# Degrees, node update and node input merged into one unrolled block over pairs of tiles

### What does this kernel compute?

```python
h = relu(layernorm(x))                                    # 3125 nodes, 256 wide
gate = sigmoid(silu(edge_attr @ W1 + b1) @ W2 + b2)       # 53125 edges
aggr = segment_sum(gate * h[src], dst)
x = x + h + silu(concatenate([h, aggr]) @ U1 + c1) @ U2 + c2      # node update
h = relu(layernorm(x))
y = silu(h @ W_in.T + b_in)                               # node input
inv_deg = 1 / max(in_degree, 1)
out = term = y
for i in range(1, 7):                                     # diffusion
    term = segment_sum(term[src], dst) * inv_deg / i
    out = out + term
x = x + out @ W_out.T + b_out
```

### What does the change do?

The three blocks become one, `node_stage`, written out over 13 pairs of tiles in 20 steps. In step s, TensorE turns pair s, multiplies pair s-1 by U1, adds up pair s-2 with U2, turns the normalised pair s-5 and multiplies pair s-6 by W_in; the SiLU and the split of y of pair s-7 come in the same step. The products with U1 take 250 columns at a time instead of 125. The variance is taken for two pairs at a time, so Sqrt and Silu alternate on ScalarE seven times. The bias c2 is added by GpSimd to x1 and no longer by a matmul, the tiles are turned straight from h and sums, the factor 1/1024 goes into U1, and ScalarE's SiLU replaces the sigmoid and VectorE's product. The weights are loaded at the end of `edge_messages`' queue. The gather of the patch ids (step 3), their turning (steps 7 to 9) and the keys (step 10) lie between the pairs. The buffer `attrs` of the sorting path becomes a view of `acc`.

```diff
+            sp.dma_start(t.u1[:, :, :], U1.rearrange("(m p) n -> p m n", p=128)).then_inc(t.w_node, 16)
+            sp.dma_start(t.u2[:, :, :], U2.rearrange("(m p) n -> p m n", p=128)).then_inc(t.w_node, 16)
...
+PAIRS = [tuple(range(n, min(n + 2, NT))) for n in range(0, NT, 2)]
+NP = len(PAIRS)
+GROUPS = [tuple(range(p, min(p + 2, NP))) for p in range(0, NP, 2)]
+
+
+def node_stage(nc, t, y_dram, ids_dram):
...
+        psV = pb("psV", [128, 2, D])
+        psT2 = pb("psT2", [128, 512])
+        psY = pb("psY", [128, 2, D])
+        psX = pb("psX", [128, 512])
...
+        UP, DOWN, LN, TURN2, IN, OUT = 1, 2, 4, 5, 6, 7
...
+        STEPS = NP + OUT
...
+        group_at = lambda s: [g for g in range(len(GROUPS)) if s == GROUPS[g][-1] + (LN - 1)]
...
+            for s in range(STEPS):
+                if s < NP:
+                    pool.tensor_tensor(t.x1[:, tiles(s), :], t.x1[:, tiles(s), :], t.h[:, tiles(s), :], ALU.add).then_inc(base_set, 1)
+                    pool.wait_ge(base_set, s + 1)
+                    pool.tensor_tensor(t.x1[:, tiles(s), :], t.x1[:, tiles(s), :],
+                                       c2_all[0:P, :].rearrange("p (o d) -> p o d", o=1).to_broadcast([P, len(PAIRS[s]), D]), ALU.add
+                                       ).then_inc(base_ready, 1)
+                if s == 3:
+                    pool.wait_ge(rows_ready, 1)
+                    for u in range(2 * PC):
+                        pool.indirect_dma_start(out=raw[:, u, :], out_offset=None, in_=ids_dram[u // PC].rearrange("(n o) -> n o", o=1),
+                                                in_offset=bass.IndirectOffsetOnAxis(ap=t.patch_row[0:P, u % PC:u % PC + 1].bitcast(U32), axis=0)
+                                                ).then_inc(raw_in, 16)
+                p = s - OUT
+                if p >= 0:
+                    pool.wait_ge(rest_ready, p + 1)
+                    pool.tensor_scalar(t.term[0][:, tiles(p), D:2 * D], rest[:, 0:len(PAIRS[p]), :], LOW, None, ALU.mult).then_inc(low_ready, 1)
...
+            for s in range(STEPS):
+                if s < NP:
+                    for n in PAIRS[s]:
+                        if n > 1:
+                            pe.wait_ge(copied, n - 1)
+                        for m in range(4):
+                            of = t.h[:, n, m * 128:(m + 1) * 128] if m < 2 else t.sums[:, n, (m - 2) * 128:(m - 1) * 128]
+                            last = nc.tensor.transpose(psT[:, n % 2, m * P:(m + 1) * P], of, t.ident[0:P, 0:P])
+                        last.then_inc(turned_, 1)
+                p = s - TURN2
+                if 0 <= p < NP:
+                    pe.wait_ge(h2_ready, p + 1)
+                    if p > 0:
+                        pe.wait_ge(copied2, p)
...
+                    last.then_inc(turned2, 1)
+                p = s - UP
...
+                    pe.wait_ge(copied, PAIRS[p][-1] + 1)
+                    if p > 1:
+                        pe.wait_ge(hid_ready, p - 1)
...
+                        for m in range(4):
+                            last = nc.tensor.matmul(psU[:, p % 2, o * 2 * P:o * 2 * P + wide(p)], u1[:, m, o * 128:(o + 1) * 128],
+                                                    catT[:, p % 2, m, 0:wide(p)], start=(m == 0), stop=(m == 3))
+                    last.then_inc(up_done, 1)
+                if s == 1:
+                    pe.wait_ge(squared, 1)
...
+                        last = nc.tensor.matmul(to[:, 0:b - a], t.ones[0:P, :], split[:, a:b], start=True, stop=True)
+                    last.then_inc(summed, 1)
+                if s == 3:
+                    pe.wait_ge(starts_ready, 1)
...
+                    last.then_inc(rows_set, 1)
+                p = s - DOWN
+                if 0 <= p < NP:
+                    pe.wait_ge(hid_ready, p + 1)
+                    if p > 0:
+                        pe.wait_ge(x1_ready, p)
...
+                    last.then_inc(down_done, 1)
+                if 0 <= s - ROUND_AT < len(rounds):
+                    r = s - ROUND_AT
+                    pe.wait_ge(raw_floats, 1)
...
+                p = s - IN
+                if 0 <= p < NP:
...
+                    pe.wait_ge(copied2, p + 1)
+                    if p > 0:
+                        pe.wait_ge(act_ready, p)
...
+                    last.then_inc(in_done, 1)
...
+            for s in range(STEPS):
+                p = s - OUT
+                if p >= 0:
+                    act.wait_ge(in_done, p + 1)
...
+                    nc.scalar.activation(sg[:, 0:len(PAIRS[p]), :], psY[0:P, 0:len(PAIRS[p]), :], ACT.Silu).then_inc(act_ready, 1)
+                if s < NP:
+                    for i, n in enumerate(PAIRS[s]):
+                        act.wait_ge(turned_, n + 1)
...
+                p = s - UP
+                if 0 <= p < NP:
+                    act.wait_ge(up_done, p + 1)
+                    if p > 1:
+                        act.wait_ge(down_done, p - 1)
+                    for o in range(2):
+                        last = nc.scalar.activation(hid[:, p % 2, o, 0:wide(p)], psU[:, p % 2, o * 2 * P:o * 2 * P + wide(p)], ACT.Silu,
+                                                    bias=c1c[:, o:o + 1])
+                    last.then_inc(hid_ready, 1)
+                if s == 2:
+                    act.wait_ge(norm_set, 1)
+                    nc.scalar.activation(big[:, 1:2], big[:, 0:1], ACT.Sqrt).then_inc(norm_set, 1)
+                for g in group_at(s):
+                    act.wait_ge(var_ready, g + 1)
+                    nc.scalar.activation(rstd[:, group_tiles(g)], nmr[:, group_tiles(g)], ACT.Sqrt).then_inc(std_ready, 1)
+                    act.wait_ge(norm_ready, g + 1)
...
+                        last.then_inc(h2_ready, 1)
+                p = s - OUT
+                if p >= 0:
+                    act.wait_ge(acc_ready, p + 1)
+                    nc.scalar.copy(t.term[0][:, tiles(p), 0:D], t.acc[:, tiles(p), :]).then_inc(high_ready, 1)
...
+            dve.wait_ge(t.w_node, 16 * NODE_LOADS)
+            v.tensor_scalar(u1[:, 2:4, :], u1[:, 2:4, :], 1.0 / MSG_SCALE, None, ALU.mult).then_inc(scaled_u, 1)
...
+            def keys():
+                source, local = ids[:, 0:PATCHES], ids[:, PATCHES:2 * PATCHES]
+                dve.wait_ge(raw_placed, len(rounds))
...
+            for s in range(STEPS):
+                p = s - OUT
+                if p >= 0:
+                    at, n = tiles(p), len(PAIRS[p])
+                    dve.wait_ge(act_ready, p + 1)
+                    v.tensor_scalar(t.acc[:, at, :], sg[:, 0:n, :], t.scale[0:P, 0:1], None, ALU.mult).then_inc(acc_ready, 1)
...
+                    dve.wait_ge(base_ready, p + 1)
+                    dve.wait_ge(down_done, p + 1)
+                    v.tensor_tensor(t.x1[:, at, :], t.x1[:, at, :], psV[0:P, 0:len(PAIRS[p]), :], ALU.add).then_inc(x1_ready, 1)
...
+                for g in group_at(s):
+                    at = group_tiles(g)
+                    for n in range(at.start, at.stop):
+                        last = v.bn_aggr(mv[:, n, :], moments[:, n, :])
+                    link(last)
...
+                    v.reciprocal(nmr[:, at], var[:, at]).then_inc(var_ready, 1)
+                    dve.wait_ge(std_ready, g + 1)
+                    v.scalar_tensor_tensor(out=nmr[:, at], in0=mv[:, at, 0], scalar=-1.0, in1=rstd[:, at],
+                                           op0=ALU.mult, op1=ALU.mult).then_inc(norm_ready, 1)
...
+                p = s - TURN2
+                if 0 <= p < NP:
+                    dve.wait_ge(turned2, p + 1)
+                    if p > 1:
+                        dve.wait_ge(in_done, p - 1)
+                    v.tensor_copy(hT[:, p % 2, :, 0:wide(p)], psT2[:, 0:4 * P].rearrange("p (m c) -> p m c", m=2)[:, :, 0:wide(p)]
+                                  ).then_inc(copied2, 1)
+                if s == 3:
+                    dve.wait_ge(rows_set, 1)
+                    v.tensor_copy(t.patch_row[0:P, :], psX[0:P, 0:PC]).then_inc(rows_ready, 1)
+                    bound()
+                if s == 4:
+                    degrees()
+                if s == ROUND_AT - 1:
+                    dve.wait_ge(raw_in, 16 * 2 * PC)
+                    v.tensor_copy(raw_f[:, :, :], raw[:, :, :]).then_inc(raw_floats, 1)
+                if 0 <= s - ROUND_AT < len(rounds):
+                    place_round(s - ROUND_AT)
+                if s == ROUND_AT + len(rounds):
+                    keys()
...
-            edge_messages(nc, t, h_dram, attr, in_order[2])
-            t.moments = nodes.enter_context(nc.sbuf_tensor("moments", [P, NT, 6], FP32))
-            degrees(nc, t)
-            node_update(nc, t, U1, c1, U2, c2)
-            node_input(nc, t, y_dram, ids_dram, Win, bin_)
+            edge_messages(nc, t, h_dram, attr, in_order[2], U1, c1, U2, c2, Win, bin_)
+            node_stage(nc, t, y_dram, ids_dram)
```

More of the change, by code:

```diff
@@ L54 @@
 PC = PATCHES // P
+NODE_LOADS = 7
 MAGIC = 1.5 * 2.0 ** 23
@@ L749, in node_update @@
```

(217 more changed lines are left out.)

225 lines of the change are left out of this document (82 added, 143 removed).

### What did one profiled run look like?

The page is one execution under the profiler, slowest core; times in us unless marked ns, Lnnn a source line. Parts: engine busy times, 40 slices in busy tenths (PEclk is TensorE's granted clock), DMA queues, the critical chain, the costliest instruction groups (busy, mean ns, idle before and its releaser), DMA issues. The chain is left out here.

```text
span 1898.9 us, 31989 instructions
## 1 busy us (share of the span) xinstructions
PE 1743.3 (92%) x9175; PEld 1100.0 (58%) x9175; DVE 925.9 (49%) x1882; ACT 888.3 (47%) x1821; POOL 578.0 (30%) x540
## 2 busy tenths in 40 slices
PE   2699999999999994975599999999999999999988
PEld 1477777777777773764356665444444444444445
DVE  6377777777777776333466664222222222221121
ACT  2488888888888881323256664222222222220011
POOL 3577777777777752113200000000000000000000
PEclk8699999999999996996789999999999999999989
DMA  6444444444444420001100000000000000000002
GB/s 153 115 114 114 111 114 112 113 113 114 111 113 112 113 79 17 1 10 40 40 1 1 1 1 1 1 1 0 1 1 1 0 1 1 0 1 1 1 7 68
DMA packets 101836, 90.06 MB, mean 47 GB/s; under 512 B 72512, under 2 KB 87432, under 8 KB 101750
## 3 DMA queue, kind: packets, MB, share of 16 engines
q0 software_dynamic: 22304, 58.80, 10.9%
q1 hardware_dynamic: 78582, 29.34, 6.3%
q10 hardware_dynamic: 874, 0.95, 0.2%
HBM read 79.42 MB, written 10.03 MB: 47 GB/s over the span
## 5 line engine op out<-in xcount | busy, mean ns | idle before, releaser
L1180 PE MATMUL ps_term<-term,counts 125*128 125x512 f16 x3750 | 880.0, 382 | 0.0
L1180 PEld LDWEIGHTS ps_term<-term,counts 125*128 125x128 fp8e4 x3750 | 367.6, 98 | 443.6 <-issue 1.4
L579 POOL DMA_INDIRECT hg<-h_nodes,src_of x440 | 502.3, 1142 | 146.3 <-issue 133.5
L604 PE MATMUL psG<-w,hid 128*128 128x256 f32 x1760 | 427.9, 386 | 0.0
L604 PEld LDWEIGHTS psG<-w,hid 128*128 128x128 f32 x1760 | 317.6, 190 | 72.2 <-ACT psG L649 34.1
L1279 DVE SCALAR_TENSOR_TENSOR val<-ps_term,inv_deg,low_sum 125x256 f32<-125x256 f32 x150 | 72.6, 484 | 500.9 <-ACT low_sum L1232 500.9
L1232 ACT ACTIVATE low_sum<-ps_term,inv_deg 125x256 f32<-125x256 f32 x150 | 71.0, 473 | 392.0 <-PE ps_term L1180 392.0
L698 DVE TENSOR_TENSOR sums<-sums,psA 125x257 f32 x440 | 184.9, 420 | 47.8 <-DVE sums L698 46.5
L1190 PE MATMUL ps_count<-hot_key,hot_part 128*128 128x125 f16 x625 | 168.4, 277 | 16.0 <-DVE hot_key L1271 14.7
L725 DVE SCALAR_TENSOR_TENSOR msg<-gate,hg 128x1024 f32<-128x1024 f32 x110 | 134.8, 1225 | 88.3 <-ACT gate L680 88.3
L680 ACT ACTIVATE gate<-psG 128x512 f32<-128x512 f32 x220 | 131.2, 597 | 47.9 <-PE psG L604 47.9
(11 more groups left out here) (231 smaller groups left out, 1320.5 us busy)
## 6 DMA issues: line engine op xcount, KB each, us to landing
attr_tile<-in_edge_attr SPq DMA_DIRECT2D x440, 32.0 KB
hg<-h_nodes,src_of POOLq DMA_INDIRECT x440, 2.8
x<-in_x SPq DMA_DIRECT2D x5, 560.0 KB
h_nodes<-h SPq DMA_DIRECT2D x5, 560.0 KB
y_nodes<-acc SPq DMA_DIRECT2D x5, 560.0 KB
out<-x SPq DMA_DIRECT2D x5, 560.0 KB
u<-in_L_gnn_U SPq DMA_DIRECT2D x1, 512.0 KB
x<-in_x SPq DMA_DIRECT2D x5, 65.0 KB
```

What stands on the lines that cost most here:

```text
L579: pool.indirect_dma_start(out=hg[:, n % DEEP, j % NW, :], out_offset=None, in_=h_dram[:, :], in_offset=bass.IndirectOffsetOnAxis(ap=t.src_ ...
L604: last = nc.tensor.matmul(psG[:, j, :], hid[:, g.slot, j % 2, m, j // 2 * WIN:(j // 2 + 1) * WIN], w2[:, m, :], start=False, stop=(j % 2 = ...
L1180: return nc.tensor.matmul(ps[b % SL][:, 0:2 * D], pe_at, term[n][:, k, :], start=(k == 0), stop=(k == NT - 1))
```

### How long did it take before?

| | |
|---|---|
| median of 3 runs | 1900.83 us |
| the profiled execution's own time | 1900.77 us |
| its span | 1898.9 us |
| mean granted TensorE clock | 0.957 of full |
| TensorE busy, whole span | 1743.3 us (92%) |
| VectorE / ScalarE / GpSimd busy | 925.9 / 888.3 / 578.0 us |

### What did the forecast say?

The prediction took TensorE to bound the merged block throughout: 127 us for 25 tiles plus 6 for small matmuls, 13 for Sqrt and keys, 4 at the start and 22 at the end, 172 against 229 us. Kernel: 1844 us, range 1828 to 1862.

### Faster or slower?

The edit saved 3.9% of the run time.

The changed kernel takes 1826.62 us, the median of 4 runs (1822.7 to 1830.2), against 1901.71 us for the kernel before (1900.74 to 1902.77): a ratio of 0.9605, with a 95% interval of 0.9583 to 0.9626.

A forecast was written before the change was run, and what follows sets the result against it.

The forecast's parts named there:

- The update is bound by TensorE at full clock: Node update before the change: TensorE busy 18.5 of 20 us, 3.94 us a tile, falling to about 3.5 us.
- The U1 products fall from 2.08 to 1.9 us a tile at 256 columns: Update's products with U1: 2.08 us a tile before, 1.9 us at the rate of the 256-column rows.
- The input is bound by the hand-over between engines: Node input before the change: TensorE busy 11 of 20 us at clock 0.67; about 1.6 us a tile after.
- About 22 us in the last six steps: End of the merged block: about 22 us added as single pairs pass between engines with the clock lower.
- 2 us for each of seven Sqrt groups, with the keys 13 us: Merged block: table load and chain around each Sqrt hold TensorE about 2 us, seven times; with keys about 13 us.
- 4 us at the start: Start of the merged block: a term of 4 us added to the block's time.
- The diffusion stays as it is: Behind the block: the diffusion and the edge messages were claimed to stay as they are.
- the 172 us forecast: Whole merged block, degrees to diffusion: sum of all terms, 57 us less than the 229 us before.
- the small matmuls: Merged block: 6 us of TensorE matmuls for norms, edge counts and ids.
- Lockstep at 12 us a step: Merged block, strongest way to slower: 20 steps waiting through engines take 240 us, kernel 1912 us; slower overall given 0.04.

### Why was the prediction right in direction and too small?

**The cause of the gain.** The stretch of degrees, node update and node input, called the block here, fell from 229.3 to 149.0 us, and what carried it is that TensorE stopped waiting, not that one stage hides the other. Singly tested, the parts are worth: 24.8 us for the head (weights loaded in advance, and degrees, norms and patch rows done beside the tiles: putting this alone back made the block 24.8 us longer, of which 7.9 us are VectorE instructions that took longer beside GpSimd's and had not been slow in the kernel before); 23.8 us for ScalarE's order in the input (in the kernel before, normalising one chunk ahead alone shortened the stretch by that much); 12.6 us for a second PSUM bank for the products with U1 (alone, in the kernel before); 7.6 us for the patch keys moved off the end (put back there alone, in the changed kernel); 3.8 us for running the input beside the update at all (with the input's steps moved behind the update's, the block grew by that much); 1.9 us for products of 250 columns (taken 125 at a time again). The sum is 74.5 of 80.3 us, but parts measured in different kernels need not add up, and without the 7.9 us it is 66.6 us. About 6 to 14 us are left for what was not run alone: the bias matmul that fell away (0.24 us a tile in the trace before, 6 us for 25), and the 14.2 us between the update's last work and the input's first transpose in the kernel before, in which the normalisation of all tiles was prepared. The changed kernel and all its variants normalise between the pairs.

**"The update is bound by TensorE at full clock": the step that failed.** The prediction took TensorE's busy share, 18.5 of 20 us, as the proof that a tile's 3.94 us were work, and subtracted only the wide products and the bias, to 3.5 us. The changed kernel needs 3.0 us in a step without a wait. The difference of about 0.5 us, 12 us for 25 tiles, was a wait: on average 0.27 us shown in the timeline ahead of a tile's products with U1, waiting for VectorE to free the single bank. The second bank alone, in the kernel before, took a tile from 4.00 us on average to 3.48 us. The trace of the kernel before lists this wait (6.8 us in 23 pieces), and the prediction put it at nothing. The work that was subtracted was about right in sum: from 3.48 to 3.0 us.

**"The U1 products fall from 2.08 to 1.9 us a tile at 256 columns."** They fell to 1.70 us, but little of it for their width: with 125 columns again, they take 3.57 us a pair, 1.79 us a tile. The 2.08 us were the group's busy time, in which overlapping lengths and a first tile at the lower clock (3.43 us against 2.05 us) are counted; from start to start the products took 1.89 us before. The forecast subtracted 0.2 us, and 0.19 us went, of which 0.09 us is the width: the size was right by luck.

**"The input is bound by the hand-over between engines."** Right, and what TensorE needs for a tile of it was sized well: the input's two products, bias and two transposes cost 2.95 us a pair, 1.48 us a tile, against 1.6 forecast. That a stage bound by hand-over can be repaired in place was not seen; in the kernel before, normalising one chunk ahead in ScalarE's queue gave 23.8 us.

**"About 22 us in the last six steps."** This term, added for pairs that pass from engine to engine at the end, was mis-sized. TensorE began them at 843.27 us and the block ended at 869.51 us, 26.2 us, of which about 13.7 us are its work at full clock that the sum counts elsewhere (five pairs of the input less one tile, their transposes, one tile with U2); so about 12.5 us were added, not 22. TensorE waited 1.0 us for a normalised group and 4.2 us for SiLUs, lost 1.7 us in the products from 851.69 to 855.87 us at the lower clock, and the last tile took 4.6 us from its last product to the end.

**"2 us for each of seven Sqrt groups, with the keys 13 us."** The price of the chain through Sqrt and normalisation was a little too high: before the last six steps, TensorE waited 7.3 us for normalised tiles, in five waits (the sixth below is the 1.0 us already counted), and 2.6 us for VectorE's copy of turned tiles, 9.9 us in all.

```profile
PE psT L859 <- ACT h L955: 8.3, 6, 3.2
```

The loads of ScalarE's tables are there, seven for Sqrt at 1.28 us each. The Trainium skill (ScalarE: Activation LUTs, What ACT_TABLE_LOAD costs) gives 1283 ns a load, which this trace has to the nanosecond, and 2.66 us for a whole switch with a drain behind it. Here the next activation starts 1.30 us after the load does (load at 851.56, Sqrt at 852.86 us), so the measurement decides for 1.3 us.

**"4 us at the start."** It was 7 us: TensorE waited 2.3 us for the scaled U1, and at the lower of its two clock levels its first sixteen transposes took 1.8 us and its first products with U1 3.0 us more than later ones. This takes back some of the errors above.

**"The diffusion stays as it is."** The change touches nothing there, but everything behind the block was 4.7 us longer in the profiled execution; 3.0 us of that is the lower clock in the output stage's last chunk, told in the last section. In sum, the block came out 23 us under the 172 us forecast: about 12 us for the wait in the update, 9.5 us for the last steps, 3 us each for the input's tiles and for Sqrt and keys, and 2 us for the small matmuls, less 3 us at the start and 3 to 4 us of smaller pieces. The rest came out 4.7 us over, and the kernel about 18 us under.

**"Lockstep at 12 us a step."** This was the way to slower, with each step waiting through all engines, and it did not come about: steps 6 to 11 took 8.96 to 11.32 us, with at most one wait of TensorE in each, of 1.7 us or less.

### What carries over to other kernels?

Before merging two stages, look at each for a wait that its own order or a missing buffer makes: moving one loop body up in ScalarE's queue gave 23.8 us in the kernel before and one more PSUM bank 12.6 us, each in a few lines; the two were not run together. A busy share of 93% with a short wait in every period is not a bound; multiply the wait by the periods, and expect more than it shows. Overlapping two stages that both need TensorE gave 3.8 us here; the stretches worth covering were those in which it had nothing to do, the head with its loads and the key chain at the end.

### What did the runs show of the hardware?

VectorE slows down beside GpSimd. In the changed kernel, GpSimd adds h and c2 to x1 from 721.84 to 733.30 us, while VectorE works on tiny rows; VectorE's timeline across the end of that:

```profile
728.15 1.35 DVE L512 CAST bip<-bir 3x256 bf16<-3x256 f32 x1
729.54 1.30 DVE L513 CAST biw<-bip 3x256 f32<-3x256 bf16 x1
730.87 1.24 DVE L514 TENSOR_SCALAR biw<-biw,ident 3x256 f32<-3x256 f32 x1
732.14 1.44 DVE L515 TENSOR_TENSOR biw<-bir,biw 3x256 f32<-3x256 f32 x1
733.62 0.28 DVE L516 CAST bip<-biw 3x256 bf16<-3x256 f32 x1
733.93 0.28 DVE L517 CAST biw<-bip 3x256 f32<-3x256 bf16 x1
```

The casts of 3 x 256 take 1.35 and 1.30 us, about the length of one of GpSimd's instructions (1.26 to 1.82 us), and 0.28 us once those are done. The scaling of U1, 0.43 us in the run that loads the weights inside the block, where it began before GpSimd's first add, took 1.48 us, and TensorE waited 2.3 us for it. That agrees with the Trainium skill (SBUF — State Buffer, Who interferes with whom): an instruction of VectorE that has two inputs in SBUF or runs in a two-port mode is fully blocked while an instruction of GpSimd holds the port pair they share. Holding GpSimd's first add back until VectorE has scaled U1 was not tried.

A wait of TensorE costs more than it shows. A second bank took away waits that show as 0.27 us a tile on average, and a tile fell by 0.52 us. In the tile of 4.06 us the rows say where the 0.58 us went: 0.32 us is the wait shown; the transposes before it are 0.65 us long, but in an unbroken stream the next row starts 0.48 us after them; and the products behind it took 1.89 us from start to start, against 1.79 us without the wait.

The output stage, which the change doesn't touch, ran part of its last chunk at the lower clock in some executions and not in others. Windows over that chunk, of the changed kernel and then of the one with the keys at the end:

```profile
1806.60:1818.60 12.00, 9.60 (x25) 5.54 (x25) 2.21 (x3) 0.00 (x0) 0.00 (x0) 0.72 0.18 53
```

```profile
1810.10:1822.10 12.00, 9.36 (x36) 5.57 (x35) 2.42 (x3) 0.00 (x0) 0.00 (x0) 1.00 0.19 53
```

The granted clock was 0.72 in the one and 1.00 in the other, and the chunk's products took 9.6 and 6.6 us. From the end of the block to the end of the kernel, the four profiled kernels with 0.72 in this window took 953.7 to 954.3 us, and the four with 1.00 took 949.4 to 952.3 us. The kernel before with ScalarE's order repaired is among the first four, so the change isn't needed for it. What decides it stays open, and with one trace of each kernel it isn't shown whether the change makes it more likely.
